# Dropping ties at a cumulative-mass limit: one VectorE pass handed to ScalarE, and a flag asked for two rows earlier

## The diff under test

ScalarE writes, for each row tile, (E - upper) x 2^60 into `tie_row[1]`; VectorE scans the ties as before, adds to that distance a 1 where the scan's count is below the row's allowance, and keeps what is at least 1. The pass that wrote `E` back is gone. ScalarE makes the distance in both attention steps and in either branch. `UT` gets another place in memory, `drop_ties` of A1 no longer waits for the whole adjacency chain (the reading of products does), and TensorE sums the second flag of A1 within the chain, after the row tile NT - 3, where it first waits for that tile's result.

```diff
+LIFT = 2.0 ** 60
...
-        with ExitStack() as whole:
-            UT = sb("u_turned_fb", [P, 2, 4 * KB, P], F32, whole)
...
+            with ExitStack() as s6:
+                UT = sb("u_turned_fb", [P, 2, 4 * KB, P], F32, s6)
             UA = sb("u_rows_a", [P, NT, D], F32, scope)
...
+        limit_ready, row_diff = sem("limit_ready"), sem("row_diff")
...
+            def diff_row(name):
+                def step(t, b):
+                    wait(act, kept, KEEP[name] + t)
+                    wait(act, row_diff, KEEP[name] + t)
+                    act.activation(tie_row[1], E[:, bass.ds(t, 1), :], ACT.Identity, bias=lifted[:, bass.ds(t, 1)],
+                                   scale=LIFT).then_inc(row_diff, 1)
+                return step
...
-            pipeline(act, (0, strip_of_turned("A0")))
+            act.wait_ge(limit_ready, 1)
+            pipeline(act, (0, diff_row("A0")), (1, strip_of_turned("A0")))
...
-            pipeline(act, (0, strip_of_turned("A1")))
+            act.wait_ge(limit_ready, 2)
+            pipeline(act, (0, diff_row("A1")), (1, strip_of_turned("A1")))
...
                         if t == T_FIRST + 1:
                             pe.wait_ge(t_done, t + 1)
                             raised(name, 0)
+                        if t == NT - 3:
+                            pe.wait_ge(t_done, t + 1)
+                            raised(name, 1)
                     pe.wait_ge(t_done, NT)
-                    raised(name, 1)
...
                     dve.tensor_tensor_scan(tie_row[0], EQ[:, t, :], EQ[:, t, :], 0.0, ALU.add,
                                            ALU.max).then_inc(s, 1)
-                    dve.wait_ge(s, 5 + 3 * t + 1)
+                    dve.wait_ge(s, 5 + 2 * t + 1)
+                    dve.wait_ge(row_diff, KEEP[name] + t + 1)
                     dve.scalar_tensor_tensor(out=tie_row[1], in0=tie_row[0], scalar=qlim[:, t:t + 1],
-                                             in1=EQ[:, t, :], op0=ALU.is_ge, op1=ALU.mult).then_inc(s, 1)
-                    dve.wait_ge(s, 5 + 3 * t + 2)
-                    dve.scalar_tensor_tensor(out=E[:, t, :], in0=tie_row[1], scalar=-2.0, in1=E[:, t, :],
-                                             op0=ALU.mult, op1=ALU.add).then_inc(s, 1)
-                    dve.wait_ge(s, 5 + 3 * t + 3)
+                                             in1=tie_row[1], op0=ALU.is_lt, op1=ALU.add).then_inc(s, 1)
+                    dve.wait_ge(s, 5 + 2 * t + 2)
...
+                    dve.wait_ge(t_done, NT)
                     link_y(t, 1, dve.scalar_tensor_tensor(out=row(Y, t), in0=OUT[b][:, 0:D], scalar=one(rkept, t),
...
                 def keep_untied(t, b):
                     drop_ties(t)
-                    keep_e(t, b)
+                    wait(dve, strip_turned, SCO[name] + t - 1)
+                    dve.scalar_tensor_tensor(out=kept_t[b][:, 0:N], in0=tie_row[1], scalar=1.0, in1=E[:, t, :],
+                                             op0=ALU.is_ge, op1=ALU.mult, accum_out=one(zkept, t)).then_inc(kept, 1)
+
+                def set_limit():
+                    dve.tensor_scalar(lifted, upper, -LIFT, None, ALU.mult).then_inc(limit_ready, 1)
...
-                    dve.wait_ge(t_done, T_FIRST if name == "A0" else NT)
+                    dve.wait_ge(t_done, T_FIRST)
```

More of the change, by code:

```diff
@@ L134, in build @@
         nmr = sb("neg_mean_rstd", [P, NT])
-        small = sb("small", [P, 33, NT])
+        small = sb("small", [P, 34, NT])
         nmax, zsum, rz, rowsum, rrow, colsum, rcol = (small[:, k, :] for k in range(7))
@@ L138, in build @@
         den, rden, ra = (small[:, 15 + k, :] for k in range(3))
-        nudged, relu_sum, sign_sum, upper, below, above, strict, ties, qlim, short, over, acc, open_, tied, bad = (
-            small[:, 18 + k, :] for k in range(15))
+        nudged, relu_sum, sign_sum, upper, below, above, strict, ties, qlim, short, over, acc, open_, tied, bad, lifted = (
+            small[:, 18 + k, :] for k in range(16))
         top8 = sb("top8", [P, 2, NT, 8])
@@ L1515, in keep_untied @@
                     drop_ties(t)
-                    keep_e(t, b)
+                    wait(dve, strip_turned, SCO[name] + t - 1)
[3 more added lines that the diff above has]
+                    dve.tensor_scalar(lifted, upper, -LIFT, None, ALU.mult).then_inc(limit_ready, 1)
                 with dve.If(unsettled < 1):
+                    set_limit()
                     mark(flag_ready)
                     mark(flag_read)
-                    dve.wait_ge(t_done, T_FIRST if name == "A0" else NT)
+                    dve.wait_ge(t_done, T_FIRST)
                     pipeline(dve, (0, keep_e), (2, read(GA[name], read_a)), peel=NT)
```

## The computation

```python
logits = Q @ W2 @ K.T / TAU                       # 1354 x 1354
idx = jnp.argsort(-logits, axis=1)
csum = jnp.cumsum(jax.nn.softmax(vals, axis=1), axis=1)
k_i = jnp.sum(csum < P_NUC, axis=1) + 1
keep = ranks < k_i[:, None]                       # back in the row's order
A = softmax(where(keep, logits, -inf))
...
for s in range(2):
    A = _adj_from_feats(Xa, W1, W2, W3)
    Xf = Rf @ Xf;  Xb = Rb @ Xb;  Xa = A @ Xa     # Rf, Rb: the normalised adjacency
    Z = Z + (Xf @ U1[s] + Xb @ U2[s] + Xa @ U3[s])
```

## Baseline

| | |
|---|---|
| median of 3 runs | 1202.8 us (1197.0 to 1203.67) |
| profiled execution | 1198.75 us, span 1196.9 us |
| busy over the span: PE, DVE, ACT | 949.0 us (79%), 774.0 us (65%), 482.1 us (40%) |
| window 1097 to 1167 us (tail of A1): PE, DVE, ACT busy | 53.37, 68.64, 10.75 us of 70 |
| L1486, tie scan on DVE, 128x1354 | 11 times, mean 2965 ns |
| L1489, verdict on DVE | 11 times, mean 1630 ns |
| L1492, dropped ties taken off e_rows on DVE | 11 times, mean 1570 ns |
| L1498, keep on DVE | 22 times (A0 and A1), median 1627 to 1629 ns |
| L588, a pass of ACT over a tile of e_rows, 128x1354 | 104 times, mean 1411 ns |

### Its profile

One profiled execution on the slowest core, in us unless ns is written; L12 is line 12 of the kernel. 1 busy time (PEld: TensorE's weight loads), 2 busy tenths in 40 slices (PEclk: granted clock), 3 DMA queues, 4 the chain that ended last, 5 costly groups with the idle time before them and its releaser, 6 DMA issues.

```text
span 1196.9 us, 14038 instructions
## 1 busy us (share of the span) xinstructions
PE 949.0 (79%) x4873; PEld 782.5 (65%) x4873; DVE 774.0 (65%) x1297; ACT 482.1 (40%) x864; POOL 37.6 (3%) x101
## 2 busy tenths in 40 slices
PE   4998799957999779996789589978795078856874
PEld 3788688856899778995578358867442044545753
DVE  4653455453566436774589974324699999979993
ACT  4104644263232323326578612233688830211112
POOL 0000000000000000000130000001000000000000
PEclk9998899978999899997999799989998588997997
DMA  8000000000000000002124200003021000000001
GB/s 340 18 1 1 21 1 1 1 1 1 1 0 0 19 1 2 0 0 47 49 72 127 68 0 1 0 19 84 0 72 49 0 24 25 1 0 1 0 0 47
DMA packets 42895, 32.68 MB, mean 27 GB/s; under 512 B 3218, under 2 KB 40796, under 8 KB 42844
## 3 DMA queue, kind: packets, MB, share of 16 engines
q1 hardware_dynamic: 42844, 32.02, 8.8%
HBM read 30.63 MB, written 1.39 MB: 27 GB/s over the span
## 4 chain that ended last, share of the span: by engine, by line
PE 20%; DVE 13%; issue 13%; ACT 7%; ACTq 0%; DVEq 0%; POOL 0%
PE out L777 6%; ACT u_rows_a L588 3%; PE turned_ps L911 3%; PE scores L893 3%; DVE e_strip L1486 2%; PE scores L808 2%; DVE small L1269 2%; DVE run L1370 1%; DVE e_strip L1489 1%; DVE e_rows L1492 1%; PE scores L818 1%; PE turned_ps L893 1%; DVE tmp L1361 1%; PE scores L687 1%; PE turned_ps L818 1%
## 5 line engine op out<-in xcount | busy, mean ns | idle before, releaser
L588 ACT ACTIVATE u_rows_a<-e_rows,small 128x1354 f32<-128x1354 f32 x104 | 146.5, 1411 | 20.1 <-DVE small L1308 20.1
L777 PE MATMUL out<-h_rows,adj_strip 128*128 128x256 f32 x484 | 109.9, 384 | 0.0
L748 PE MATMUL out<-feat,adj_t 128*128 128x256 f32 (+1 forms) x484 | 107.5, 380 | 1.5 <-DVE x_rows L1084 1.5
L748 PEld LDWEIGHTS out<-feat,adj_t 128*128 128x128 f32 x484 | 91.4, 189 | 15.6 <-DVE x_rows L1084 1.9
L777 PEld LDWEIGHTS out<-h_rows,adj_strip 128*128 128x128 f32 x484 | 92.4, 195 | 12.2
L893 PE MATMUL scores<-feat_fb,adj_strip 128*128 128x512 f32 x154 | 73.8, 638 | 16.8 <-ACT feat_fb L603 13.3
L1314 DVE SCALAR_TENSOR_TENSOR tmp<-e_rows,small 128x1354 f32<-128x1354 f32 x52 | 84.6, 1626 | 0.0
L482 ACT ACTIVATE y_rows<-scores,small 128x1354 f32<-128x1354 f32 x22 | 30.7, 1393 | 129.8 <-DVE small L1221 129.7
L677 PE MATMUL turned_ps<-ident,tmp 128*128 128x128 f32 x132 | 30.0, 325 | 55.3 <-ACT tmp L423 38.1
L893 PEld LDWEIGHTS scores<-feat_fb,adj_strip 128*128 128x128 f32 x154 | 31.5, 207 | 56.5 <-issue 38.9
L1221 DVE TENSOR_REDUCE small<-scores 128x1354 f32 (+1 forms) x22 | 34.5, 1569 | 45.2 <-PE scores L788 45.2
(11 more groups left out here) (325 smaller groups left out, 2208.6 us busy)
## 6 DMA issues: line engine op xcount, KB each, us to landing
adj_strip<-in_adjT SPq DMA_DIRECT2D x22, 704.0 KB, 4.7
adj_t<-in_adjT SPq DMA_DIRECT2D x11, 704.0 KB, 13.2
u_weights<-in_L_gnn_U SPq DMA_DIRECT2D x8, 256.0 KB, 4.8
x_rows<-in_x SPq DMA_DIRECT2D x2, 512.0 KB, 3.9
tmp<-in_L_gnn_W_stack SPq DMA_DIRECT2D x2, 512.0 KB, 4.7
out_rows<-y_rows SPq DMA_DIRECT2D x2, 512.0 KB
tmp<-in_L_gnn_U SPq DMA_DIRECT2D x2, 256.0 KB, 2.8
x_rows<-in_x SPq DMA_DIRECT2D x1, 384.0 KB, 5.3
```

Source lines behind the costliest of these rows:

```text
L588: act.activation(out2[:, (k % 2) * N:(k % 2 + 1) * N], E[:, t, :], [ACT.Relu, ACT.Sign][k % 2], bias=nudged[:, t:t + 1], accum_out=[relu_s ...
L748: ins = pe.matmul(bank[:, 0:n], AT[:, j, cols(t)], features[:, j, 0:n], start=(j == 0), stop=(j == NT - 1))
L777: ins = pe.matmul(OUT[b][:, 0:D], ADJ[:, b, j, :], H[:, j, :], start=(j == 0), stop=(j == NT - 1))
```

## Timing with the edit

Change in run time: -1.4%.

| | before | changed |
|---|---|---|
| median | 1199.9 us (4 runs, 1196.37 to 1203.67) | 1182.72 us (4 runs, 1182.14 to 1183.93) |
| ratio | | 0.9858, 95% interval 0.9819 to 0.9897 |
| profiled execution's span | 1196.9 us | 1181.0 us |

The change takes 17.2 us off the median and 15.9 us off the span of the profiled execution. The 1.3 us between them are within the spread of the kernel before, whose runs lie up to 7.3 us apart. The forecast was 1189 us, with a range whose lower end was 1184: the side was right, the size too small.

The account below looks back on a forecast made before the run. VectorE was taken to bound the second attention step's tail: 11 to 15 us off nine tiles, 1.7 off the second, flag nothing, first step costing 0 to 1. Sum about -14, from 1202.8 to 1189 us, range 1184 to 1195.

Parts of the forecast that it names:

- The main cause: Tail of the second attention step: VectorE bounds the 8.88 us tile, and removing its 1.58 us pass over e_rows shortens it.
- The hidden pass: Tail of the second attention step: ScalarE's distance, 1.41 us, can run during VectorE's 2.89 us scan and so is hidden.
- the term for the tile's period in the tail: Second attention step: VectorE's tile some 7.25 us, TensorE may hold it at 7.5; 1.2 to 1.65 us saved each.
- The count of tiles: Second attention step: the last nine tiles shorten, 11 to 15 us together, and the second tile brings its 1.7 us.
- The base: Whole kernel: the time before the change, 1202.8 us, from which about 14 us were taken.
- The early flag worth nothing: End of adjacency chain: TensorE stands 7 us, ScalarE's first distance follows the chain; first kept tile near 1080.5, as before.
- The first attention step: No ties dropped there; ScalarE makes eleven distances for nothing, beside work that TensorE bounds: 0 to 1 us.

## Looking back

### Why the prediction was right in its mechanism and too small in its size

**The main cause, right.** The gain is the VectorE pass that took dropped ties off e_rows. With this half alone (flag and waits as before) the kernel took 1185.02 us, 16.1 us below before; the full change, on the same chip, took 1185.98 us. In the traces the time from the first to the last product read falls from 83.49 to 68.80 us, 14.7 us, and to 68.79 us with this half alone. VectorE was and is the bound there: a tile took 8.88 us and takes 7.21, of which 1.57 us is the pass itself.

The Trainium skill, VectorE: DVE Perf Modes, section "The TRN2 errata", gives (N+151)/0.96 ns for an fp32 `tensor_tensor` addition; carried over to a pass that also reads two fp32 tensors, the estimate at 1354 columns is 1568 ns. The trace agrees: the pass taken out and the new keep, neither of which reads a value per row, take 1570 ns. The same page's "Rules for kernel authors" says of chained operations on this engine to keep down their number, not the semaphores between them. The trace agrees: one pass less of four gave 1.67 us a tile, some 0.04 us of it hand-over.

**The hidden pass, right.** ScalarE's distance takes 1.42 us and lies under the 2.97 us scan; after the first tile no verdict waits for it.

**The size, wrong.** The step that failed is the term for the tile's period in the tail. The forecast had VectorE's remaining passes at some 7.25 us, but feared that TensorE would hold the tile at 7.5, because it had read a turn and gather of 7.83 us; so it put the gain at 1.2 to 1.65 us a tile over nine tiles, 11 to 15 us, and took about 13 into its sum. The runs showed a period of 7.21 us, a gain of 1.67 us a tile: TensorE holds none of these tiles. The 7.83 us came from a pair that began at the low clock (0.51 during its turn, 0.92 during its gather), after a wait of 2.91 us that VectorE's length had caused. The next pair of the same trace, after a wait of 0.96 us, took 6.17 us:

```profile
1114.20 1.42 PE L818 MATMUL scores<-ident,tmp 128*128 128x128 f32 x11 [0.96 <-DVE tmp L1498]
1115.46 4.91 PE L777 MATMUL out<-h_rows,adj_strip 128*128 128x256 f32 x22
```

In the changed kernel's steady tail the waits are 0.96 to 1.52 us, the granted clock is 1.00 (0.92 before), and turn and gather take 6.16 or 6.17 us each time; the shorter tile took away the wait and the slow pairs with it. The last turn, too, took 1.42 us instead of 2.61.

The count of tiles was off as well, the other way: nine tiles and the second one were to gain. In the traces eight periods, from the first product read to the ninth, gave 13.3 us (71.0 to 57.7), the two products behind them 1.4 us, nearly all of it the faster turn, and everything ahead of the first product only 1.3 us. There VectorE was ready 3.7 us earlier but waited 2.42 us for TensorE's first gather, which took 6.09 us (the turn and it at a granted clock of 0.72). From the third-last row of the adjacency chain on, the trace is 15.9 us shorter, where about 14 were forecast.

**The base.** The forecast subtracted its 14 us from 1202.8 us, the median of three runs of a kernel that ranges from 1196 to 1204; over four runs it is 1199.9 and over ten on another occasion 1201.08. That is 2.9 us of the 6.3 us between forecast and result; the larger gain, 17.2 us where 14 were forecast, is nearly all the rest, and the traces account for 15.9 us of it. The range of 1184 to 1195 us had no room for both. It was missed by 1.3 us, less than the 3.3 us between the changed kernel's own medians on the two occasions (1182.72 and 1185.98 us, 17.2 and 15.1 us below before): the gain is sure, the side of the range's end is not.

**The early flag worth nothing, right as placed.** The forecast had TensorE wait 7 us for the flag, then two rows of some 11 us, the chain's end near 1075.5 us, and the first tile kept near 1080.5. Measured: a wait of 4.5 us, since VectorE raised its flag 2.8 us earlier than before, then 13.2 us for the two rows, one of them at a granted clock of 0.50, later 0.71 (its product 5.42 us instead of 3.62), the chain's last result out of ScalarE at 1075.6, the first tile kept at 1080.2. That the times agree so well is luck, as the first two figures were off by about as much in opposite ways; the mechanism does not hang on it. That the reason is ScalarE's order is shown, not argued: with the early flag alone and VectorE's old passes, which need nothing from ScalarE, the kernel took 1193.06 us, 8.0 us below before; with the full change and only the first two distances moved between ScalarE's last copies for the chain, it took 1171.82 us where the changed kernel took 1185.98. Of these 14.2 us, 9.6 lie in the stretch that the move acts on; the rest is not shown to come from it. In the changed kernel the first verdict waits 10.06 us for a distance of 1.41 us that ScalarE, idle for 10.43 us, had further down its program, behind the chain's last result. The Trainium skill, PSUM — Partial Sum Buffer, section "Engine vs sequencer instructions", calls ScalarE's queue strictly first in, first out; the trace agrees.

**The first attention step, right.** Its eleven unused distances cost nothing that can be seen: from reading its first flag to the mark that the next weights are ready it took 74.86 us in the changed kernel and 75.02 us in the kernel with the early flag alone, which makes no distances; it took 73.72 us before, and 73.95 us in the kernel with two distances moved, which makes all eleven here.

### What to carry to other kernels

A pass moved from the bounding engine to an idle one brings its whole length, once per tile, if it fits under another pass of the same tile and the first engine still ends last; what the next engine then holds should be read from its rows at the clock that it will have, not from rows slowed by the waits that the change removes. When work is moved to another engine, look also at the first tile: the moved instruction takes its place in that engine's order, and behind a long chain it can cost what an earlier start elsewhere would have gained (here 8 to 10 us). And take the base from enough runs when they range over more than half a per cent.

### What the runs showed of the hardware that was not expected

- Rows of the adjacency chain ran slowly at places that the waits beside them do not tell apart: in the kernel with the pass moved to ScalarE but flag and waits as before, one row's product took 5.31 us instead of 3.62, right behind a row at the usual pace, with no flag between and after the same wait of 2.27 us; the kernel with the early flag and VectorE's old passes had such a row (5.30 us) ahead of the flag as well. Four of the six traces have another, 4.7 to 5.1 us, at 1037 to 1039 us. In those four TensorE had waited 6.2 to 6.6 us for the step's first flag and took 11.9 to 12.2 us for the gather behind it; in the other two it had waited 5.6 us and took 11.2 us. Whether that wait is the cause is not shown. With these slow places, 53.3 to 57.4 us pass from the first flag's sum to the chain's third-last row, ahead of the place where the kernels differ most.
- In the kernel with the first two distances made earlier, TensorE went from the chain into the tail without its usual drop. Its first tile was kept before the chain ended (1075.6 us) and its second at 1077.8, so TensorE waited 0.47 and 0.42 us before the first two turns; both took 1.42 us and the first gather 4.91 us, where the changed kernel, after waits of 5.18 and 3.54 us, had turns of 2.58 and 2.61 us and a gather of 6.09. TensorE: Matmul & The Clock Gate in the Trainium skill, Part 1, gives the two levels of 1.2 and 2.4 GHz and calls the lower one the idle state. The granted clocks agree: a mean of 0.63 in the changed kernel from 1080 to 1095 us, and 1.00 in the other from 1076 to 1084 us.
- A pass of VectorE with a value per row as its scalar took 1.63 us, and with a constant 1.57 us, at the same width and with the same sum on the side.
